# An eigenvalue search of two rounds of 32 shifts, with the weights' passes woven between the graphs' front parts

**Profile.** The page is one execution under the profiler, slowest core; times in us unless marked ns, Lnnn a source line. Parts: engine busy times, 40 slices in busy tenths (PEclk is TensorE's granted clock), DMA queues, the critical chain, the costliest instruction groups (busy, mean ns, idle before and its releaser), DMA issues. The chain is left out here.

```text
span 830.2 us, 15686 instructions; the slowest of 8 cores (813.9 to 830.2 us)
## 1 busy us (share of the span) xinstructions
PE 752.4 (91%) x4041; PEld 533.7 (64%) x4041; DVE 650.2 (78%) x4407; ACT 337.8 (41%) x1070; POOL 200.8 (24%) x709
## 2 busy tenths in 40 slices
PE   7999999999999999667685888999999999999897
PEld 5777666676777777455534645567766766776485
DVE  7999999999999999999999855643676367546515
ACT  3444444444444444464625023433343324433321
POOL 3555555554444444230201000000000000000000
PEclk9999999999999999868687678888999999999999
DMA  8500000000000000012000030000003000300101
GB/s 167 129 1 2 2 1 2 2 2 2 2 3 2 2 2 2 7 45 70 34 0 1 1 95 1 0 1 1 1 0 96 1 2 6 90 1 1 47 1 49
DMA packets 11220, 18.07 MB, mean 22 GB/s; under 512 B 2441, under 2 KB 3075, under 8 KB 11131
## 3 DMA queue, kind: packets, MB, share of 16 engines
q1 hardware_dynamic: 11131, 17.07, 7.9%
HBM read 13.14 MB, written 3.93 MB: 21 GB/s over the span
## 5 line engine op out<-in xcount | busy, mean ns | idle before, releaser
L64 PE MATMUL hh_warm<-idle 128*128 128x256 bf16 x763 | 129.8, 284 | 0.0
L64 PEld LDWEIGHTS hh_warm<-idle 128*128 128x128 bf16 x763 | 68.3, 102 | 20.0
L373 ACT ACTIVATE y_scaled<-hh_y,off_and_ab_inv 120x119 f32<-120x119 f32 (+58 forms) x118 | 36.8, 311 | 72.4 <-DVE junk_y L509 72.4
L1435 POOL TENSOR_TENSOR rs<-ve,half_power 120x1 f32<-120x1 f32 x16 | 8.8, 548 | 232.3 <-DVE ve L1792 232.3
L659 DVE SCALAR_TENSOR_TENSOR pivot_table<-q_inv,fold_noff,pivot_table 120x12 f32<-120x12 f32 (+1 forms) x354 | 64.5, 224 | 0.0
L365 ACT ACTIVATE hh_c_norm<-hh_c_s,half_power 120x1 f32<-120x1 f32 x118 | 34.8, 295 | 61.7 <-DVE junk L475 61.7
L656 DVE RECIPROCAL q_inv<-pivot_table 120x12 f32<-120x12 f32 (+1 forms) x354 | 59.6, 209 | 0.1
L276 PE MATMUL hh_matrix<-u_row,vn_row 1*120 1x120 f32 x236 | 54.6, 310 | 4.6 <-DVE u_row L529 2.3
L196 POOL TENSOR_TENSOR qt<-qt,q_add 120x120 f32<-120x120 f32 x118 | 52.6, 446 | 12.9 <-ACT q_add L383 6.0
L260 PE MATMUL hh_y<-mat_a,hh_c_xcol 120*120 120x120 f32 x236 | 55.1, 315 | 0.2 <-POOL hh_c_xcol L204 0.2
L276 PEld LDWEIGHTS hh_matrix<-u_row,vn_row 1*120 1x120 f32 x236 | 33.0, 176 | 33.5 <-DVE u_row L529 33.5
(11 more groups left out here) (495 smaller groups left out, 2095.8 us busy)
## 6 DMA issues: line engine op xcount, KB each, us to landing
front_x<-in_x SPq DMA_DIRECT2D x1, 3840.0 KB, 24.6
x<-in_x SPq DMA_DIRECT2D x16, 240.0 KB, 4.8
out<-x SPq DMA_DIRECT2D x16, 240.0 KB, 2.5
raw<-in_L_gnn_W_lang SPq DMA_DIRECT2D x1, 1024.0 KB, 7.0
raw<-in_L_gnn_W_grav SPq DMA_DIRECT2D x1, 1024.0 KB, 6.7
raw<-in_L_gnn_W_O SPq DMA_DIRECT2D x1, 1024.0 KB, 7.5
raw<-in_L_gnn_W_V SPq DMA_DIRECT2D x1, 1024.0 KB, 10.2
w<-in_L_gnn_W SPq DMA_DIRECT2D x2, 256.0 KB, 26.8
```

Source lines behind the costliest of these rows:

```text
L64: nc.tensor.matmul(bank[:, 0:WARM_COLUMNS], idle[:, 0:P], idle[:, 0:WARM_COLUMNS], start=True, stop=True)
L373: A(ys[:, rest], ps_y[0:N, rest], ACT.Copy, scale=pair_inv[:, 0:1]).then_inc(hh["ys"], 1)
```

**Timings so far.**

- time before, median of 3 runs: 831.54 us (831.43 to 831.95)
- the profiled execution: its own time: 832.28 us
- its span, slowest core (core 0): 830.2 us
- spans of cores 0, 1, 4, 5: 830.2, 829.0, 829.8, 828.3 us
- spans of cores 2, 3, 6, 7: 815.2, 814.3, 813.9, 815.3 us
- the four weight loads of 1 MB, issue to landing: 7.0, 6.7, 7.5, 10.2 us
- busy on core 0: PE, DVE, ACT, POOL: 752.4 (91%), 650.2 (78%), 337.8 (41%), 200.8 us (24%)

**Reference program.**

```python
h = jnp.maximum(_layernorm(x, axis=-1), 0.0)          # x: (128, 120, 512)
x = x + _L0_gnn_ref(h, adj, ...)                      # layer 0
h = jnp.maximum(_layernorm(x, axis=-1), 0.0)
x = x + _L1_gnn_ref(h, adj, ...)                      # layer 1

# layer 0
Ln = dinv[:, None] * Lap * dinv[None, :]              # 120 x 120, one for all graphs
_, U = jnp.linalg.eigh(Ln)
agg = jnp.einsum('vn,bvd->bnd', U, features)
h = jax.nn.relu(agg @ W1 + b1)
x = h @ W2 + b2
...                                                   # pooled attention (g, theta, phi), w_y = wo * y
w_y = (w_y - bn_mean) * (inv_std * bn_gamma) + bn_beta     # batch norm over the nodes
z = w_y + x
return jnp.einsum('nv,bvd->bnd', U, z) + z

# layer 1: products with W_lang, W_grav, W_V and W_O, from which K is made
z_l, z_g, v = h @ W_lang.T, h @ W_grav.T, h @ W_V.T
...                                                   # K from zn zn^T and exp(-d2), over the mask
return (K @ v) @ W_O.T
```

**Modification.**

`GRID` is 32, `SHIFTS` 16, `ROUNDS` 1, `SOLVES` 7: one round of 32 shifts, one more of 2 x 16, and seven solves in place of five. The five weights are cut into 29 single steps (`WEIGHT_STEPS`). Three stand at the beginning, two beside each of the graphs 0 to 12: one between a graph's transposes and its product with W1, one behind the product. Graphs 0 to 6 stand ahead of round 0's counting, graphs 7 to 13 ahead of round 1's, graphs 14 and 15 behind it, ahead of the zero products, of which there are now 50. The batch norm's vector is made on POOL between graphs 3 and 4, and the row of `wo_raw` is scaled on ACT. W_grav is loaded into a second buffer at the start, with W_lang; W_O and W_V are each loaded where a buffer comes free.

```diff
-GRID = 16
-SHIFTS = 12
-ROUNDS = 2
-SOLVES = 5
+GRID = 32
+SHIFTS = 16
+ROUNDS = 1
+SOLVES = 7
...
+WEIGHT_STEPS = [(0, s) for s in range(8)] + [(1, s) for s in range(8)] + [(2, s) for s in range(4)] \
+    + [(3, s) for s in range(8)] + [(4, 0)]
+AT_BEGIN = 3
+GRAPHS_OF = [range(0, 7), range(7, 14), range(14, B)]
...
+    return WEIGHT_STEPS[AT_BEGIN + 2 * g:AT_BEGIN + 2 * g + 2]
...
-WARM_SOLVES, WARM_SIGNS, WARM_TAIL, WARM_END, WARM_LAST = 76, 12, 18, 6, 3
+WARM_SOLVES, WARM_SIGNS, WARM_TAIL, WARM_END, WARM_LAST = 50, 12, 18, 6, 3
```

PE's order beside the search, and behind the last round:

```diff
-                for kind, k in SIDE_OF[section]:
-                    if kind == "weight":
-                        prep.pe[k](pe)
...
+                for g in GRAPHS_OF[section]:
+                    if g == 0:
+                        for weight, step in WEIGHT_STEPS[:AT_BEGIN]:
+                            prep.pe[weight](pe, step)
+                        front.pe_begin(pe)
+                    if g + 1 < B:
+                        front.pe_begin(pe, g + 1)
+                    beside = steps_beside(g)
+                    for weight, step in beside[:1]:
+                        prep.pe[weight](pe, step)
+                    front.pe_graph(pe, g)
+                    for weight, step in beside[1:]:
+                        prep.pe[weight](pe, step)
...
-                    warm_products(nc, keep.idle, ps_a, WARM_SOLVES)
-                else:
-                    beside_round(it + 1)
+                beside_round(it + 1)
+            warm_products(nc, keep.idle, ps_a, WARM_SOLVES)
```

```diff
+                    beside = steps_beside(g)
+                    front.act_graph(act, g)
+                    for weight, step in beside[:1]:
+                        prep.act[weight](act, step)
+                    front.act_graph_end(act, g)
+                    for weight, step in beside[1:]:
+                        prep.act[weight](act, step)
```

The batch norm, taken from DVE and given to POOL (ahead of `pool_scale(4)`), and the loads:

```diff
-                    prep.dve_variance(dve)
...
-                elif it == 1:
-                    prep.dve_norm(dve)
...
+                T(bn[:, 5:6], bn[:, 3:4], const[0:N, 2:3], ALU.add).then_inc(s_bn, 1)
+                pool.wait_ge(s_bn, 1)
+                T(bn[:, 6:7], bn[:, 5:6], const[0:N, 0:1], ALU.pow).then_inc(s_bn, 1)
...
-                sp.dma_start(raw[:, :, :], w[big[0]].rearrange("(c p) h -> p c h", p=P)).then_inc(s_wp, 16)
+                sp.dma_start(raw[:, :, :], w[big[0]].rearrange("(c p) h -> p c h", p=P)).then_inc(s_raw, 16)
+                sp.dma_start(raw2[:, :, :], w[big[1]].rearrange("(c p) h -> p c h", p=P)).then_inc(s_raw2, 16)
```

More of the change, by code:

```diff
@@ L214, in _ @@
             turn_q(STEPS - 1)
[L216 to L220, removed]
+            for g in range(B):
+                if g == 4:
                     prep.pool(pool)
[L223 to L226, removed]
                 front.pool_scale(pool, g)
@@ L383, in _ @@
                 A(q_add[:, :], ps_r[0:N, 0:N], ACT.Copy, scale=c["vcn"][:, 0:1]).then_inc(hh["qm"], 1)
[L385 to L392, removed]
+            front.act_begin(act, [lambda w=w, s=s: prep.act[w](act, s) for w, s in WEIGHT_STEPS[:AT_BEGIN]])
+            for number, graphs in enumerate(GRAPHS_OF):
+                for g in graphs:
+                    beside = steps_beside(g)
[5 more added lines that the diff above has]
+                        prep.act[weight](act, step)
+                if number == 0:
                     for side in range(2):
@@ L1226, in fold_value_weights @@
-            def fold_value_weights(pe):
-                before = turns[0]
-                for part, c in PASSES:
-                    bank_ = prep.bank[c % 2]
-                    if part == "high":
-                        pe.wait_ge(s_wv, before + PASS_OF["low", c - 2] if c >= 2 else before)
-                        for r in range(DC):
-                            last = nc.tensor.matmul(bank_[:, :], raw2[:, r, c * P:(c + 1) * P], wo_full[:, r, :],
-                                                    start=(r == 0), stop=(r == DC - 1))
-                    else:
-                        pe.wait_ge(s_wv, before + PASS_OF["high", c])
-                        last = nc.tensor.matmul(bank_[:, :], minus[:, :], wvo[0][:, c, :], start=False, stop=True,
-                                                skip_group_check=True)
+                    part, j = PASSES[step]
@@ L1240, in fold_value_weights, with transpose_output_weight @@
                     last.then_inc(s_wpe, 1)
                     turns[0] += 1
-            def transpose_small(pe):
+                return run
+            def transpose_output_weight(pe, r):
+                pe.wait_ge(s_raw, 32)
+                pe.wait_ge(s_wv, turns[0] - (0 if r == 0 else 1))
+                high_bank = next_bank()
+                for c in range(DC):
+                    last = nc.tensor.transpose(high_bank[:, c * P:(c + 1) * P], raw[:, r, c * P:(c + 1) * P],
+                                               ident[:, :])
+                last.then_inc(s_wpe, 1)
@@ new lines, in fold_value_weights @@
+            def fold_value_weights(pe, step):
+                before = turns[0] - step
+                part, c = PASSES[step]
+                bank_ = prep.bank[c % 2]
+                if step == 0:
+                    pe.wait_ge(s_raw2, 32)
+                if part == "high":
+                    pe.wait_ge(s_wv, before + PASS_OF["low", c - 2] if c >= 2 else before)
+                    for r in range(DC):
+                        last = nc.tensor.matmul(bank_[:, :], raw2[:, r, c * P:(c + 1) * P], wo_full[:, r, :],
+                                                start=(r == 0), stop=(r == DC - 1))
+                else:
+                    pe.wait_ge(s_wv, before + PASS_OF["high", c])
+                    last = nc.tensor.matmul(bank_[:, :], minus[:, :], wvo[0][:, c, :], start=False, stop=True,
+                                            skip_group_check=True)
+                last.then_inc(s_wpe, 1)
+                turns[0] += 1
```

158 lines of the change are left out of this document (70 added, 88 removed).

**Estimate beforehand.** DVE was taken to bound the search; 28.4 us net off its chain and 2.5 us of lateness put the seam at 454.4, plus a 349.5 us main stage and 1.3 gave 805.2 us, range 788 to 814.

**After the run.** The kernel now needs 4.9% less time.

The changed kernel takes **790.98 us** (median; lowest 789.93), the kernel before 831.63 beside it: ratio 0.9508, 95% interval 0.9486 to 0.9529. The forecast was 805.2 in a range of 788 to 814; the time is that of rival A (790). One of the changed kernel's four executions took 837.92 us, with all cores of one die at 827 to 836 us at a lower clock; executions of either kernel do so now and then, and the ratios compare only those that don't.

A forecast was written before the change was run, and what follows sets the result against it.

The forecast's parts named there:

- rival A: Main stage: no low-clock stretch on any core, because the fold's passes are split; 790 us, chance 0.22.
- What bounds: Search ahead of the seam: DVE hardly waits, so each us off its chain is a us off the time.
- Part 1: Search rounds on DVE: two rounds of 44.4 and 43.1 us replace 120.0, link pitch 0.583 us; gain 32.5 us.
- Part 2: DVE's added work: larger pick +1.0 us, two more solves +3.06; net gain of the DVE chain 28.4 us.
- Part 3: Work beside DVE in the search: PE finishes section 0 2.0 us late, section 1 0.5 us late at most.
- The seam: Boundary between search and main stage: moves from 480.3 us to 454.4.
- Part 4: Main stage: clock 0.81 begins with the fold again, at about 392, for 161 us; main stage lasts 349.5 us.
- B: Search: PE becomes the bound, section 0 8.4 us late, section 1 some 2; seam 462, time 813 us, chance 0.14.
- C: Main stage: low clock holds throughout on some core, slower than before; 842 us, chance 0.04.
- D: Search rounds: a 16-lane link costs far more than the line; at pitch 1.03, 53 us more; chance 0.04.

The follow-up runs named there:

- e7: Changed kernel with five solves instead of seven and 22 zero products instead of 50: 788.06 us, ratio 0.9467.
- e9: Changed kernel with the fold's eight passes in a row behind graph 8's product, word for word e1, on a third chip: 794.27 us, ratio 0.9548.
- e10: Old search of three rounds and five solves, with the weaving and batch norm on GpSimd, word for word e2, on a third chip: 829.43 us, ratio 0.9940.
- e11: Kernel before with 10, 14 and 32 zero products ahead of graphs 8, 9 and 10: 817.71 us, ratio 0.9825, over three executions in which no core fell.
- e12: Changed kernel with 12 products of 512 float32 columns, results dropped, ahead of graph 7's product: 812.83 us, ratio 0.9765.
- e3: Changed kernel (two rounds, seven solves) with each weight's passes in a block ahead of graph 0, 3 or 7 instead of woven: 810.72 us, ratio 0.9919.
- e5: The kernel before, unchanged, profiled on a second chip: 832.61 us, ratio 1.0002.
- e1: Changed kernel with the eight passes folding W_V with W_O in a row behind graph 8's product: 794.32 us, ratio 0.9715.
- e2: Old search of three rounds and five solves, with the changed kernel's weaving and batch norm on GpSimd: 817.74 us, ratio 0.9999.
- e4: Changed kernel with 88 zero products in place of 50 behind graph 15: 791.21 us, ratio 0.9678.
- e8: Changed kernel with 12 and 28 zero products in PE's two idle gaps at the start: 791.02 us, ratio 0.9502.

**Why the prediction was right in the search and wrong behind it.**

- **What bounds.** DVE bounds in front of the seam: e7's two solves show in the time one for one (3.1 against 3.06).
- **Part 1, rounds.** Pitch 0.581 against 0.583. Round 0 took 44.9 with its wait of 1.16, so 43.8 against 44.4; the last 43.07 against 43.1.
- **Part 2.** Pick 2.16 and 2.15, solves 1.53 each: as forecast. But from the pick to the seam it is 454.3 - 424.5 = 29.8 us, against 480.3 - 455.9 = 24.4 before: +5.4 where I had +4.1. The cover that I named ("some 4 us of PE, then 50 zero products, beside 14 us of solves: hidden") hid the work, but ended 4.2 us too early, and the half speed behind it costs 1.8 us at L354, where the kernel before waited 0.4. That term was missing.
- **Part 3.** Waits 1.16 and 0 on core 0 (0 to 0.4 on the others) against 2.0 and 0.5: the first is there, at about half its size, the second isn't. The sections ran at 0.89 and 0.95, where I had 0.88 and 0.76. Loads, GpSimd's batch norm and graphs 14 and 15 stayed hidden.
- **The seam.** 454.3 against 454.4, but with errors that cancel: rounds and waits 88.0 against 87.5 + 2.5, that is -2.0; the part behind the pick +1.3; the start +0.6 (336.5 against 335.9).
- **Part 4, the step that failed.** "If the stretch begins with it again, at about 392 ... the main stage is 349.5." It didn't begin; the main stage is 335.3. This 14.2 is the whole miss of 805.2 - 791.0: 99 x 0.127 = 12.6 for a stretch that wasn't there, and 1.6 because 336.9, core 7's length, was that much above core 0's at the full clock. The time lies in the range of 788 to 814 because the range took in rival A. I took the nearest event in the trace, the start of the fold, as what sets the stretch off. e9 and e10 part the two: the fold in a row without the stretch, and the stretch 10 us ahead of the fold. e11 and e12 put the weight on the half-speed pause with heavy passes at its end.
- **Rival A** came, and its price is right to 1 us, in part by luck (seam 454.3 for 452, main stage 335.3 for 336.9), but its reason (the split row) is refuted by e9. **B** stayed away because of the weaving. e3 has its mechanism: the seams stand at 470.2 to 473.5, where B had 462. That e3's 810.7 is close to B's 813 is chance, since B's time holds 12.6 us of low clock and e3's main stage has none. **C** and **D** were not seen. By the Trainium skill's rule (TensorE: Matmul & The Clock Gate, Part 1: The HAM clock gate), a limiter takes a whole die and holds while the load lasts. Here the 0.81 took the cores by neighbouring pairs (e5: 2 and 3 free, 0 and 1 not), and let go after some 160 us at the same load (e12: 238 of 249 us busy at 1.00 afterwards), on one chip after 4 us (e1); the runs decide.

**Open:** what exactly starts the stretch. The pause is neither necessary (e11's one pair; the short falls of e1, e2 and e4, 9 to 23 us behind the clock's return) nor shown sufficient. The fold's passes are not cleared by e9 either: in the traces of the kernel before and of e11 every fall lies inside the fold's second 512-column pass, and the short falls come 0.3 to 1.4 us behind it. That the same pass is followed by nothing in e9 and in the changed kernel, and that e10 and e12 fall in or behind other wide passes, says that it takes something more. Why the level lasts 4 us on one chip and 160 on three wasn't tried. A version that beats both kernels did not come out: e4 and e8 equal the changed one, and e7 leaves work out.

**What to carry to other kernels.**

Price a shorter bounding chain together with what it covered: here the rounds alone gave 7 us, the weaving alone nothing, both 27. Where a profile shows cores of one program at different clocks, keep that stretch as a term of its own, and look at what TensorE did in front of it. Where a half-speed pause ended in wide float32 passes, 15 us were lost here, and 56 zero products in that pause, under DVE's cover, took them away in three of four executions. And time zero products to the next real matmul: after 50 that ended 4 us early the clock fell, and DVE waited 1.8 us at L354; after 88 it waited 0.3.

**What the runs showed of the hardware that I had not expected.**

- The 0.81 level came in two lengths. On three chips it lasted 159 to 163 us in every trace, wherever it began: at 380.5, 388.7 or 421.6 us, on one pair of cores or on all eight. On the chip where the kernel before takes 818.12 it lasted 3.7 to 4.1 us, on one pair in each of three traces (e1, e2, e4).
- Neighbouring cores (0 and 1, 2 and 3, and so on) fell together: their spans are never more than 3.9 us apart in the 61 executions on these three chips of the kernel before, e10, e11 and e12, while two pairs of one die stand over 8 us apart in more than half of them.
- The long stretch depends on the chip: in 13 executions of the kernel before on one chip no span shows it; on three others 117 of 161 pairs do. Within one chip it differs from execution to execution. One execution of e2 on the first chip had cores 0 to 3 at 821 to 831 us; it was not traced, so whether the long stretch can come there stays open.
